# Mixing values ahead of states, and a new order of all steps, in a four-block kernel on eight cores

## The edit

The keys of the tree, of the layers and of the experts are all replaced; the tree gets a key for each tile instead of a fixed distance between the tiles. In the layers, `mix` now comes before `mix_states`: it opens the sum in PSUM, waits for each side of the mask by itself, and `mix_states` closes the sum and signals. Nothing else is changed: the same products, the same tiles and the same `FILL`.

```diff
-TREE_TIME, TREE_BEHIND = 15.35, 0.63
+TREE_TIME = 15.35
 TREE_STEPS = (
-    (0.00, "y_gate"), (0.50, "y_out"), (1.20, "y_square"), (1.40, "y_scale"), (2.10, "y_shift"), (2.50, "o_stats"),
...
+    (-3.01, 0.51, "y_out"), (-2.36, -2.09, "y_gate"), (-1.45, -0.90, "y_scale"), (-1.23, -0.70, "y_shift"),
...
+    (9.90, 11.35, "turn_l"), (9.96, 11.68, "leaf_sum"), (10.03, 13.64, "level5"), (10.09, 14.01, "level6"),
+    (10.81, 12.52, "b_square"), (10.81, 14.20, "level7"), (13.59, 14.01, "x_square"), (13.64, 14.93, "load_r"),
+    (14.59, 14.76, "x_tree"), (14.77, 16.74, "unit_r"))
 LAYER_STEPS = (
-    (-0.03, 7.41, "square1"), (0.24, 7.93, "unit1"), (1.20, 8.48, "turn1"), (1.30, 8.74, "rows1"), (2.84, 10.28, "keys"),
-    (3.04, 10.48, "queries"), (3.25, 10.69, "values"), (2.90, 10.34, "rotate_k"), (3.60, 11.04, "rotate_q"),
-    (3.74, 11.18, "spread_k"), (4.10, 11.54, "value_rows"), (4.45, 11.90, "turn_k"), (4.20, 11.64, "spread_q"),
-    (4.92, 12.39, "token_k"), (5.00, 12.63, "scores"), (5.70, 12.89, "states"), (5.60, 13.04, "mask"),
-    (6.00, 13.44, "keep_states"), (6.92, 14.36, "mix"), (6.82, 14.26, "mix_states"), (6.32, 14.51, "gate"),
-    (8.34, 15.78, "squares"), (8.54, 15.98, "gate_rows"), (9.48, 16.92, "variance"),
-    (11.02, 18.46, "heads"), (11.50, 19.10, "turn_y"), (11.88, 19.32, "gated"), (12.46, 19.55, "out"),
-    (12.54, 19.98, "square2"), (12.91, 20.35, "unit2"), (12.90, 20.39, "turn2"), (13.82, 21.26, "rows2"),
-    (14.43, 21.88, "up"), (14.86, 22.37, "gelu"), (15.35, 22.47, "down"))
+    (-0.07, 6.80, "square1"), (1.19, 7.46, "rows1"), (1.63, 11.28, "turn1"), (2.02, 7.27, "unit1"),
+    (2.77, 9.44, "value_rows"), (3.94, 10.23, "rotate_k"), (4.01, 8.02, "spread_k"), (4.01, 11.61, "keys"),
+    (4.01, 11.99, "values"), (4.14, 12.14, "queries"), (4.24, 13.04, "rotate_q"), (4.24, 9.93, "spread_q"),
+    (4.30, 12.93, "turn_k"), (4.90, 13.84, "scores"), (5.11, 10.53, "token_k"), (6.50, 13.96, "states"),
+    (6.87, 11.00, "keep_states"), (6.88, 14.13, "variance"), (6.88, 13.96, "mask"), (7.42, 14.50, "squares"),
+    (7.69, 14.73, "mix"), (7.86, 15.25, "gate"), (8.01, 15.22, "mix_states"), (8.53, 15.25, "gate_rows"),
+    (10.44, 17.05, "heads"), (10.85, 19.01, "square2"), (12.68, 17.96, "turn_y"), (13.13, 18.34, "out"),
+    (13.70, 18.91, "gated"), (13.73, 20.83, "rows2"), (14.50, 20.75, "unit2"), (14.85, 20.83, "turn2"),
+    (15.25, 21.44, "gelu"), (17.36, 21.48, "up"), (17.60, 22.42, "down"))
 EXPERT_STEPS = (
-    (1.44, 7.44, "square1"), (2.14, 8.14, "final"), (2.34, 8.34, "square_x"), (3.14, 9.14, "unit_x"), (3.54, 9.54, "turn_x"),
...
-    (5.40, 9.96, "hidden0"), (6.00, 10.66, "hidden1"), (6.20, 11.30, "lift0"), (7.00, 12.00, "lift1"),
-    (6.80, 12.00, "gelu0"), (7.60, 12.70, "gelu1"), (7.70, 12.80, "down0"), (8.60, 13.90, "down1"),
...
+    (1.02, 5.12, "square1"), (1.48, 6.94, "final"), (1.79, 8.26, "square_x"), (2.13, 9.99, "turn_x"),
...
+    (4.54, 10.08, "logits"), (4.61, 10.17, "hidden0"), (4.70, 10.66, "lift0"), (6.26, 10.80, "choose"),
...
+    (9.87, 14.16, "bias_c"), (10.06, 18.47, "down1"), (10.23, 14.50, "pick1"), (10.23, 17.60, "keep_c"),
...
 def in_order():
-    steps = [(t * TREE_BEHIND + at, t, what, -1) for t in range(TILES) for at, what in TREE_STEPS]
+    steps = [(at[t], t, what, -1) for t in range(TILES) for *at, what in TREE_STEPS]
...
+                if what == "mix":
+
+                    y = b1[t]
+                    for side in range(2):
+                        pe.wait_ge(masked, 2 * nth(l, t) - 1 + side)
+                        for c in range(TILE_CHUNKS):
+                            for j in range(2 * side, 2 * side + 2):
+                                heads = slice(2 * DH * j, 2 * DH * (j + 1))
+                                at = side * 2 * P + c * P + (j % 2) * CHUNK
+                                mm(y[c * CHUNK:(c + 1) * CHUNK, heads], Att[:, t, at:at + CHUNK], Va[:, t, tile(c)][:, heads],
+                                   j == 0, False, True)
                 if what == "mix_states":
 
                     y = b1[t]
-                    pe.wait_ge(masked, 2 * nth(l, t) - 1)
                     pe.wait_ge(states, nth(l, t))
                     if t:
-                        mm(y[:, 0:P], Qr[:, t, :], States[:, 0, P:2 * P], True, False, True)
+                        mm(y[:, 0:P], Qr[:, t, :], States[:, 0, P:2 * P], False, False, True)
                     late = slice(CHUNK, P)
-                    mm(y[late, 0:P], Qr[:, t, late], States[:, t, 0:P], t == 0, False, True)
-                if what == "mix":
-
-                    y = b1[t]
-                    pe.wait_ge(masked, 2 * nth(l, t))
-                    for c in range(TILE_CHUNKS):
-                        for j in range(PAIR):
-                            heads = slice(2 * DH * j, 2 * DH * (j + 1))
-                            at = (j // 2) * 2 * P + c * P + (j % 2) * CHUNK
-                            ins = mm(y[c * CHUNK:(c + 1) * CHUNK, heads], Att[:, t, at:at + CHUNK], Va[:, t, tile(c)][:, heads],
-                                     t == c == j == 0, True, True)
-                    ins.then_inc(mixed, 1)
+                    mm(y[late, 0:P], Qr[:, t, late], States[:, t, 0:P], False, True, True).then_inc(mixed, 1)
```

More of the change, by code:

```diff
@@ L154 @@
-EXPERT_STEPS = (
-    (1.44, 7.44, "square1"), (2.14, 8.14, "final"), (2.34, 8.34, "square_x"), (3.14, 9.14, "unit_x"), (3.54, 9.54, "turn_x"),
-    (3.75, 9.75, "rows_x"), (3.86, 9.86, "logits"), (4.54, 10.54, "shift"), (4.94, 10.94, "exps"),
-    (5.40, 9.96, "hidden0"), (6.00, 10.66, "hidden1"), (6.20, 11.30, "lift0"), (7.00, 12.00, "lift1"),
-    (6.80, 12.00, "gelu0"), (7.60, 12.70, "gelu1"), (7.70, 12.80, "down0"), (8.60, 13.90, "down1"),
-    (8.24, 12.70, "choose"), (8.50, 13.50, "turn_c"), (8.80, 14.00, "rows_c"), (9.00, 14.10, "bias_c"), (9.10, 14.40, "keep_c"),
-    (9.20, 14.50, "pick0"), (10.60, 15.50, "pick1"), (11.60, 16.60, "out_norm"))
+    (-3.01, 0.51, "y_out"), (-2.36, -2.09, "y_gate"), (-1.45, -0.90, "y_scale"), (-1.23, -0.70, "y_shift"),
@@ new lines @@
+    (-0.90, 0.10, "y_square"), (-0.76, 0.09, "o_stats"), (0.11, 3.30, "o_norm"), (3.62, 4.63, "turn_b"),
+    (4.32, 4.63, "x_scan"), (5.55, 6.16, "routes"), (5.81, 5.98, "unit_b"), (6.12, 6.72, "splits"),
[3 rows of a table added]
+    (10.81, 12.52, "b_square"), (10.81, 14.20, "level7"), (13.59, 14.01, "x_square"), (13.64, 14.93, "load_r"),
+    (14.59, 14.76, "x_tree"), (14.77, 16.74, "unit_r"))
+LAYER_STEPS = (
+    (-0.07, 6.80, "square1"), (1.19, 7.46, "rows1"), (1.63, 11.28, "turn1"), (2.02, 7.27, "unit1"),
[7 more added lines that the diff above has]
+    (15.25, 21.44, "gelu"), (17.36, 21.48, "up"), (17.60, 22.42, "down"))
@@ L161 @@
+EXPERT_STEPS = (
+    (1.02, 5.12, "square1"), (1.48, 6.94, "final"), (1.79, 8.26, "square_x"), (2.13, 9.99, "turn_x"),
+    (2.63, 8.48, "unit_x"), (3.59, 8.95, "exps"), (3.99, 10.03, "rows_x"), (4.37, 9.22, "shift"),
[4 rows of a table added]
+    (13.70, 16.37, "out_norm"))
 FOLD_STEPS = ((2.60, 1), (2.70, 2), (8.70, 3))
```

## The computation

```python
x = x + _layernorm(_L0_attn_ref(_layernorm(x), ...))   # selective scan, 16 states
x = x + _layernorm(_L0_ffn_ref(_layernorm(x), ...))    # soft tree: 8 levels, 256 leaves
x = x + _layernorm(_L1_attn_ref(_layernorm(x), ...))   # 4 layers of retention and feed-forward
x = x + _layernorm(_L1_ffn_ref(_layernorm(x), ...))    # 8 experts, the best one is taken

# one layer of retention (H = 8 heads, DH = 16)
att = jnp.einsum('bnhd,bmhd->bhnm', Q, K) * Dm
Y = jnp.einsum('bhnm,bmhd->bnhd', att, V)
Y = (Y - mu) * jax.lax.rsqrt(var + EPS)
Y = Y.reshape(B, S, D) * gn_s + gn_b
G = jax.nn.swish(x @ Wg)
return G * Y @ Wo
# and around it
Yr = _retention(_layer_norm(X, ...), ...) + X
X = jax.nn.gelu(_layer_norm(Yr, ...) @ W1[i]) @ W2[i] + Yr
```

## Baseline

| | us |
|---|---|
| median of 3 runs | 186.16 (185.4 to 186.77) |
| the profiled execution, its own time | 185.46 |
| its span, slowest of 8 cores | 183.6 (178.4 to 183.6 over the cores) |
| PE busy | 151.1 (82%) |
| DVE busy | 92.1 (50%) |
| ACT busy | 75.9 (41%) |
| POOL busy | 67.6 (37%) |

### One profiled run, no edit

How to read it: one execution, slowest core, us unless ns; L and a number is a source line. 1 busy time by engine, 2 the same in 40 slices (tenths; PEclk the granted TensorE clock), 3 DMA queues, 4 the chain that set the end, 5 groups by cost and what they waited for, 6 DMA issues and landing times.

```text
span 183.6 us, 2775 instructions; the slowest of 8 cores (178.4 to 183.6 us)
## 1 busy us (share of the span) xinstructions
PE 151.1 (82%) x999; PEld 98.3 (54%) x999; DVE 92.1 (50%) x244; ACT 75.9 (41%) x237; POOL 67.6 (37%) x101
## 2 busy tenths in 40 slices
PE   7599999999598895798977897798879897969350
PEld 2258544555164552576555665576647572957240
DVE  2136998999956523324214343434342523165743
ACT  2256434645725543323335443454425542531210
POOL 3163228766727005115133342515152517322301
PEclk9879999999999889555799999999999998589955
DMA  4925999920000000000000000000000000000000
GB/s 68 230 103 137 313 284 315 346 92 2 0 0 2 4 0 0 0 0 4 0 0 0 4 0 0 4 4 0 4 0 0 4 0 0 0 0 4 14 0 14
DMA packets 2799, 8.95 MB, mean 49 GB/s; under 512 B 321, under 2 KB 1249, under 8 KB 2530
## 3 DMA queue, kind: packets, MB, share of 16 engines
q1 hardware_dynamic: 2786, 8.77, 16.2%
HBM read 8.62 MB, written 0.15 MB: 48 GB/s over the span
## 4 chain that ended last, share of the span: by engine, by line
PE 48%; DVE 24%; POOL 10%; ACT 7%; issue 7%; DMA 3%; SPq 1%; POOLq 0%; DVEq 0%; ACTq 0%
PE psum L862 42%; DVE Hs L672 8%; POOL rs L354 4%; POOL hr L421 4%; PE psum L974 3%; ACT sq L437 3%; DMA Cs<-const 3%; DVE Hn L700 2%; DVE T L847 1%; DVE Dbu L662 1%; POOL Hc L390 1%; ACT Ht L519 1%; PE psum L1050 1%; DVE Hid L831 1%; DVE X L641 1%
## 5 line engine op out<-in xcount | busy, mean ns | idle before, releaser
L862 PE MATMUL psum<-idle 128*128 128x512 bf16 (+1 forms) x111 | 36.3, 419 | 2.0 <-DMA Cs<-const 1.0
L354 POOL TENSOR_TENSOR rs<-ss,mhalf 128x1 f32<-128x1 f32 x28 | 15.3, 548 | 56.7 <-ACT sq L437 56.6
L390 POOL TENSOR_TENSOR Hc<-Hs,Crow 128x512 f32<-128x512 f32 x15 | 19.0, 1270 | 16.2 <-DVE Hs L672 12.7
L862 PE MATMUL psum<-Ht,Wl 128*128 128x128 f32 x112 | 20.3, 319 | 2.8 <-ACT Ht L519 2.7
L475 ACT ACTIVATE psum<-Dt,Aneg 128x255 f32<-128x255 f32 x32 | 13.9, 468 | 17.4 <-DVE Hs L672 15.6
L672 DVE TENSOR_TENSOR_SCAN Hs<-psum,Dbu 128x512 f32<-128x512 f32 x16 | 19.4, 1216 | 0.4 <-POOL Hc L390 0.4
L862 PEld LDWEIGHTS psum<-Ht,Wl 128*128 128x128 f32 x112 | 16.7, 219 | 4.9 <-ACT Ht L519 4.2
L862 PE MATMUL psum<-Hc,Cs 128*128 128x512 f32 x32 | 16.9, 622 | 2.4 <-POOL Hc L390 2.4
L862 PEld LDWEIGHTS psum<-idle 128*128 128x128 bf16 x111 | 11.8, 109 | 11.5 <-issue 3.6
L421 POOL TENSOR_TENSOR hr<-hv,mhalf 128x8 f32<-128x8 f32 x8 | 13.2, 1647 | 7.6 <-DVE hv L780 7.6
L700 DVE TENSOR_SCALAR Hn<-psum,rs 128x128 f32<-128x128 f32 x16 | 5.6, 350 | 18.3 <-POOL rs L354 18.3
(11 more groups left out here) (195 smaller groups left out, 271.9 us busy)
## 6 DMA issues: line engine op xcount, KB each, us to landing
Wl<-wl SPq DMA_DIRECT2D x4, 705.0 KB, 17.1
Wd<-wd SPq DMA_DIRECT2D x1, 1092.0 KB
Crow<-bc_rows SPq DMA_DIRECT2D x1, 1024.0 KB, 11.5
Crow<-bc_rows SPq DMA_DIRECT2D x1, 768.0 KB, 8.1
Cs<-const SPq DMA_DIRECT2D x1, 679.0 KB, 13.3
Wa<-wa SPq DMA_DIRECT2D x1, 512.0 KB, 7.4
Wb<-wb SPq DMA_DIRECT2D x1, 384.5 KB, 7.5
Wa<-wa SPq DMA_DIRECT2D x1, 256.0 KB, 7.6
```

What stands on the lines that cost most here:

```text
L354: pool.tensor_tensor(rs[:, t:t + 1], ss[:, t:t + 1], mhalf[:, 0:1], ALU.pow).then_inc(done, 1)
L390: pool.tensor_tensor(Hc[n % 2], Hs[n % 2], Crow[:, n:n + 1, :].broadcast_to((P, HALVES, S)), ALU.mult).then_inc(hc_ready, 1)
L862: return pe.matmul(dst, weights, rows, start=start, stop=stop, skip_group_check=shared)
```

## Measured

Faster: a run takes 4.8% less time than it did.

| | before | after |
|---|---|---|
| median, us | 185.78 (185.17 to 186.77) | 177.5 (175.45 to 178.09) |
| profiled execution, its own time | 185.46 | 175.45 |
| its span, slowest core | 183.6 | 173.6 |
| spans over the cores | 178.4 to 183.6 | 166.2 to 173.6 |
| mean granted clock, over the cores | 0.894 to 0.942 | 0.921 to 0.967 |

The ratio is 0.952, with a 95% interval of 0.9467 to 0.9574: 8.3 us less. The forecast was 180.2 with a range of 176.0 to 184.6. The lines moved by four in the changed file, so L866 is the helper that was L862.

What follows compares the result with a forecast made beforehand. The layers were taken to decide, through two tile chains delaying each other in program order. Layers 4 to 6, experts 1, tree 0.5 us or nothing: 5.5 to 7.5 us, less about one, giving 180.2 us (176.0 to 184.6).

Steps and rivals of the forecast that it cites:

- The layers decide, 4 to 6 us in all: Four layers, about 76 of the 183.6 us span: the new order saves 1.0 to 1.5 us per layer.
- The power hr of tile 1 can start 2 us earlier, tile 0 saves 0.8 us at its product of keys: Layers: tile 1 runs some 2 us ahead, mostly slack; tile 0 saves 0.8 us at keys, 0.4 us at its feed-forward.
- Only small products follow the copied states: Mix in the layers: with the values mixed first, only one or two small products follow the copied states; no separate size.
- The experts are worth 1 us: Experts: the turn of tile 1 starts 2.0 us late; moved ahead of the second down product, it saves 1 us.
- Tree: 0.5 us or nothing: Tree: its new order saves 0.5 us or nothing, since its steps on DVE stay the same.
- New collisions take back about one: Whole kernel: new collisions and TensorE's loads take back about 1 us of the summed 5.5 to 7.5 us.
- The strongest way to slower: Layers: turn2 of tile 0 and hidden0 wait 0.7 us per layer for late masks, giving 189.0 us; slower: 0.06.

## Afterwards

### Why the prediction was right in its time, and where its steps were off

**What made the kernel 8.3 us faster.** The same instructions were put in another order on the engines, so that the second row tile (tile 1) no longer waited in the queues behind steps of the first (tile 0). Two stages gained, in the median core 4.6 us in layers 2 to 4 and 5.6 us in the experts. With only the new layers (their order and the exchanged products) the kernel took 181.9 us and each layer 18.01 us instead of 19.13; the experts then still took their 28 to 30 us. The new order of the experts brought that stage from 28.6 to 23.0 us, 4.4 to 5.2 of these 5.6 us at a like granted clock; five places alone, all of tile 1, brought it to 25.5.

**"The layers decide, 4 to 6 us in all": the size right, in part by luck; they do not decide.** Layers 2 to 4 fell from 58.7 to 54.0 us in the median core, and the experts fell by more. Of the 4.6 us, 3.4 are waits (3 x 1.12 us, inside the 1.0 to 1.5 us a layer that were forecast). The other 1.3 us were not forecast: five of eight cores before had one layer in which TensorE's granted clock was lower in part (20.3 to 20.7 us), and none after. The first layer, which the sum counted as a fourth of 19.13 us, took 21.2 us before and 22.0 after in the median core, with a granted clock under 1.00 on every core before; together with the tree it was 41.7 and 41.8 us. So the count of four layers was one too many, and by luck the clock made up for it.

**"The power hr of tile 1 can start 2 us earlier, tile 0 saves 0.8 us at its product of keys": the waits right, their worth half right.** Hr is a power on GpSimd in the head norm. The waits were real and are gone: against the row square of tile 0, hr starts 2.0 us earlier, and that product starts 0.05 us after its input instead of 0.9. But removing them does not by itself shorten the layer. With the mask, the squares, hr and the turn of y of tile 1 ahead of tile 0's unit2 and turn2 (the scaling and the transpose that open its feed-forward), and the rest of the old order kept, a layer took 19.18 us: the out product of tile 1 stood on TensorE behind tile 0's product of keys for 1.3 us. With its out, up, gelu and down moved as well it took 19.15 us: that order made two waits on ScalarE that the kernel before did not have, of tile 1's row square behind a copy of tile 0's states and of its squares behind a copy that tile 0's late turn2 feeds. With these two places changed too it took 18.55 us. This step of the prediction failed: it added up the waits that it saw and put down the rest of tile 1's lead as slack, without following the lead to the next steps of the chain, where a new order both loses it and makes waits of its own.

**"Only small products follow the copied states": true, and a small term.** With the products put back in the old order inside the changed kernel a layer took 18.34 us, so the exchange is worth 0.33 us there. Of these, 0.12 us are in tile 0, where the small products run while the states are copied, and 0.21 us in tile 1, where the values also moved ahead of tile 0's turn2. Alone in the old order the exchange made a layer 0.21 us longer.

**"The experts are worth 1 us": the term that was mis-sized, it was 5.6 us.** The prediction looked at one wait, the turn of tile 1. In the traces, from the row square of tile 1 to the turn 3.6 us became 1.5. From the shifted logits to the known choice 6.0 us became 3.6, as the choice no longer stands behind the output norm of tile 0. From the row square to the end it was 18.5 us and then 13.9, and on a core whose granted clock in that stretch was as before (0.80 against 0.79) still 14.3. Over the whole stage, cores of like clock fell from 28.6 to 23.4 us (0.86 and 0.88) and from 27.6 to 23.2 (0.91 and 0.89), so 0.4 to 1.2 of the 5.6 us go with the clock. With the turn and the choice moved alone the stage stayed at 29.1 us (ratio 1.0067, 1.0013 to 1.0121), because the next copy on ScalarE and the next lift on VectorE were not moved with them; the copy took the turn's lead away by starting 1.5 us late. The turn by itself was not run.

**"Tree: 0.5 us or nothing": no gain at a like clock.** Tree and first layer took 39.7 us before and 39.9 after on a core with a granted clock of 0.91 in each. No run has the tree's new order alone. **"New collisions take back about one":** one is in the trace, told next; its price in the kernel was not measured. The experts were taken 4.6 us too low. The profiled executions differ by 10.0 us (185.46 and 175.45, the fastest of the changed kernel's), the medians by 8.3. So 180.2 us was forecast and 177.5 measured. That this lies inside the range is in part luck: the experts' error alone is larger than the distance of 2.7 us.

**The strongest way to slower** was that turn2 of tile 0, now behind the first product of tile 1, waits for a late mask, 0.7 us a layer. That wait came as it was priced: unit2 starts 0.3 us late behind the mask, and turn2 0.4 us late behind the products of values (127.78, where unit2 had ended at 127.39), against under 0.1 us for both before. The layer is still 1.12 us shorter, so the other moves gave more than this took; what the wait costs by itself was not run.

On the queues, the Trainium skill, "PSUM — Partial Sum Buffer", section "Engine vs sequencer instructions", says that the queues of ScalarE, VectorE and GpSimdE are strict first in, first out, and that matmuls start in program order. The traces agree: with two places of the experts moved, the copy of the turned tile started on ScalarE at 165.82 only, 1.5 us after its input, right behind a copy of the other tile that began at 165.66.

### What to carry to other kernels

When two dependent chains share engines that run in program order, a wait on one engine can be worth nothing until the chain's next steps on the other engines are moved with it, and the moves make waits of their own. Here a new order in thirteen places of a layer gave 0 us, and undoing the two waits that it had made gave 0.60 us a layer; in the experts two places gave nothing and five gave 3.1 us, 2.0 of them at a like clock. So before a wait is counted as a gain, follow the freed step to the end of its chain and see at each engine what stands in front of the next one, and what the moved step now stands in front of. The last stage is a good place to begin: nothing runs behind the second tile there, and here five places gave time where thirteen in the layers gave none.

When a stage gets shorter, compare it on cores with a like granted clock before the gain is put down to the order: in the experts 4.4 to 5.2 of 5.6 us stood this comparison, in layers 2 to 4 3.4 of 4.6.

### What the runs showed that was not expected

- The same exchange of two groups of products is worth -0.33 us a layer in one order of the steps and +0.21 us in another. In the old order, sixteen small products and four larger ones took 1.47 us on TensorE with the larger ones last (108.00 to 109.47), and 1.26 us with these first (110.46 to 111.72), both at a granted clock of 1.00. With the small ones first, those of the mask's second side start at 108.33, just after that side of the mask is done (108.27), where the larger ones had covered that time before; how much of the 0.21 us this is was not measured.
- Before the change five of eight cores had one of layers 2 to 4 at 20.3 to 20.7 us, with a granted clock of 0.97 over the three layers instead of 1.00; with the 18.01 us layers no core had one. It goes with the order of the layers and not with their length: the two kernels that changed only the experts had it on five and six of eight cores, the old order with the products exchanged on one, and the six kernels with a new order in the layers on none, though in two of these a layer took 19.15 and 19.18 us. The Trainium skill, "TensorE: Matmul & The Clock Gate", section "What's actually happening", says that the clock is set by how busy the array has been. The runs fit this without proving it: on cores without such a layer TensorE was busy 48.0 of 57.0 us before and 49.7 of 54.0 after.
